# Graph layer: dense pieces regrouped and shifted, second-layer units and next transposes placed behind the block of sums

### What does this kernel compute?

```python
xn = layernorm(x)
# edges: per destination a softmax over its edges, 4 heads of 64
alpha = sum(q[dst] * k[src]) / sqrt(64); a = exp(alpha - segment_max(alpha)[dst])
gnn = segment_sum(a * v[src], dst) / segment_sum(a, dst) + x1 @ Ws + bs
# mix: linear attention (folded into one 256x256 product), layernorm, MLP of 768
x1 = xn + attention(xn)
mix = x1 + gelu(layernorm(x1) * g + b @ w_fc1 + b_fc1) @ w_fc2 + b_fc2
x = x + gnn + mix
x = x + experts(layernorm(x))
```

### Which lines change?

The eight pieces of a dense group are numbered from half group 3 on (`SHIFT`), the pieces are regrouped (first-layer pairs in pieces 3, 4, 5; second-layer units in 4, 5, 6, 7), the second layer and the transposes of the next group run behind the block of sums, and VectorE's last addition runs right behind the scores. The core of the diff (waits and counts as they are, unless shown):

```diff
+    SHIFT = 3
+    def dense(c, m):
+        return m * (U // PIECES) + (c - SHIFT) // PIECES, (c - SHIFT) % PIECES
+    FC1 = {3: (0, 1), 4: (2, 3), 5: (4, 5)}
+    FC2 = {4: (0,), 5: (1,), 6: (2, 3), 7: (4, 5)}
...
 # SyncE
-                if p == 4 and (not known or g < NG):
+                if p == 3 and (not known or g < NG):
                     sp.wait_ge(sem("m_hT_ps"), g + 1)
...
 # ScalarE
-                if p == 0:
-                    act.wait_ge(sem("m_T_ps"), g + 1)
-                    act.activation(halves(m_T[:, :], n), halves(bank(6), n), ACT.Copy).then_inc(sem("m_T_sb"), 1)
-                if p == 1:
+                if p == 0:
                     act.wait_ge(sem("m_var"), g + 1)
...
-                if p == 3:
+                if p == 2:
                     act.wait_ge(sem("m_hT_ps"), g + 1)
...
-                if p in (4, 5, 6):
-                    for f in (2 * (p - 4), 2 * (p - 4) + 1):
+                if p in FC1:
+                    for f in FC1[p]:
...
+                if p == 7 and nxt:
+                    mix_turned(g + 1, nxt)
...
 # TensorE
+            def mix_turn(g, n):
+                pe.wait_ge(sem("m_xn_in"), g * 16 + 16)
+                if not isinstance(g, int) or g >= 1:
+                    pe.wait_ge(sem("gelu"), g * NM)
+                for t in range(n):
+                    for i in range(NF):
+                        last = pe.transpose(bank(6, i * TG * P + t * P, i * TG * P + (t + 1) * P), m_xn[:, t * D + i * P:t * D + (i + 1) * P], ident[:, :])
+                last.then_inc(sem("m_T_ps"), 1)
...
-                if p == 1:
+                if p == 0:
                     pe.wait_ge(sem("m_T_sb"), g + 1)
...
-                if p == 3:
+                if p == 2:
                     pe.wait_ge(sem("m_z"), g + 1)
...
-                if p in (5, 6, 7):
-                    pe.wait_ge(sem("gelu"), g * NM + 2 * (p - 4))
+            def mix_after(g, p, n, nxt):
+                if p in FC2:
+                    pe.wait_ge(sem("gelu"), g * NM + (FC2[p][-1] + 1))
                     pe.wait_ge(sem("m_var"), g + 1)
                     for t in range(n):
-                        for f in (2 * (p - 5), 2 * (p - 5) + 1):
+                        for f in FC2[p]:
...
+                if p == 7 and nxt:
+                    mix_turn(g + 1, nxt)
...
                 if not known or 0 <= i - LAG < NHF:
                     gather_up(i - LAG, (c - LAG) % U, place, AC if known and i == LAG else 4)
+                if not known or 0 <= g < NG:
+                    mix_after(g, p, TG, 1 if known and g == NG - 1 else TG)
...
 # VectorE
-                if p == 0 and (not isinstance(g, int) or g >= 1):
-                    mix_out(g - 1, TG)
-                if p == 1:
+                if p == 0:
                     dve.wait_ge(sem("x1_ps"), g + 1)
...
-                if p == 2:
+                if p == 1:
                     dve.wait_ge(sem("m_std"), g + 1)
...
-                if p == 4:
+                if p == 3:
                     dve.wait_ge(sem("m_sx_in"), g * 16 + 16)
...
-                if p == 5:
+                if p == 4:
...
                     scores(i, c, k(0))
+                g, p = dense(c, m)
+                if p == 0 and (not known or 1 <= g <= NG + 1):
+                    mix_out(g - 1, 1 if known and g == NG + 1 else TG)
```

More of the change, by code:

```diff
@@ L71, in gps_layer_kernel @@
     assert NW % 7 == 0 and NW == NG * TG + 1 and NE == 8 and NG2 % 2 == 0 and NHF % CH == 0 and KP % CH == 0 and U % PIECES == 0
-    assert TURNS * U // PIECES == NG and (NG + 1) * PIECES < NHF and CS * H <= P
+    assert TURNS * U // PIECES == NG and (NG + 1) * PIECES + SHIFT < NHF and CS * H <= P
     HI = HT // (2 * G)
@@ L505, in step @@
                     idx_load(m * 2 + (b + 1), 1 - b)
-                g, p = m * (U // PIECES) + c // PIECES, c % PIECES
-                if known and g > NG + 1:
+                g, p = dense(c, m)
+                if known and (g < 0 or g > NG + 1):
                     return
@@ L817, in halves, with mix_turned, mix @@
                 return t.rearrange("p (k a) -> p k a", k=NF)[:, :, 0:n * P]
-            def mix(g, p, n):
+            def mix_turned(g, n):
+                act.wait_ge(sem("m_T_ps"), g + 1)
+                act.activation(halves(m_T[:, :], n), halves(bank(6), n), ACT.Copy).then_inc(sem("m_T_sb"), 1)
+            def mix(g, p, n, nxt):
                 if p == 0:
-                    act.wait_ge(sem("m_T_ps"), g + 1)
-                    act.activation(halves(m_T[:, :], n), halves(bank(6), n), ACT.Copy).then_inc(sem("m_T_sb"), 1)
-                if p == 1:
                     act.wait_ge(sem("m_var"), g + 1)
                     act.activation(m_rs[:, 0:n], m_rs[:, 0:n], ACT.Sqrt).then_inc(sem("m_std"), 1)
-                if p == 3:
+                if p == 2:
                     act.wait_ge(sem("m_hT_ps"), g + 1)
@@ L831, in mix @@
                     ins.then_inc(sem("m_hT_sb"), 1)
-                if p in (4, 5, 6):
-                    for f in (2 * (p - 4), 2 * (p - 4) + 1):
-                        act.wait_ge(sem("fc1_ps"), g * (NM // 2) + (p - 3))
+                if p in FC1:
+                    for f in FC1[p]:
+                        act.wait_ge(sem("fc1_ps"), g * (NM // 2) + (p - 2))
                         act.activation(m_gT[:, f * TG * P:f * TG * P + n * P], bank(6, f % 2 * TG * P, f % 2 * TG * P + n * P), ACT.Gelu,
                                        bias=m_col[:, 2 * NF + f:2 * NF + f + 1]).then_inc(sem("gelu"), 1)
+                if p == 7 and nxt:
+                    mix_turned(g + 1, nxt)
             def sum_keys(j, cj):
@@ L872, in step @@
                     act.activation(segD[:, :], segD[:, :], ACT.Exp).then_inc(sem("ex_made"), 1)
-                g, p = m * (U // PIECES) + c // PIECES, c % PIECES
-                if not known or g < NG:
-                    mix(g, p, TG)
+                g, p = dense(c, m)
+                if not known or 0 <= g < NG:
+                    mix(g, p, TG, 1 if known and g == NG - 1 else TG)
                 elif g == NG:
-                    mix(g, p, 1)
+                    mix(g, p, 1, 0)
             act.wait_ge(sem("acc_zero"), 1)
+            mix_turned(0, TG)
             for c in range(U):
@@ L1127, in mix @@
                     last.then_inc(sem("m_hT_ps"), 1)
-                if p in (4, 5, 6):
+                if p in FC1:
                     pe.wait_ge(sem("fc_in"), 32)
                     pe.wait_ge(sem("m_hT_sb"), g + 1)
-                    if p > 4:
-                        pe.wait_ge(sem("gelu"), g * NM + 2 * (p - 4))
-                    for f in (2 * (p - 4), 2 * (p - 4) + 1):
+                    if p > 3:
+                        pe.wait_ge(sem("gelu"), g * NM + 2 * (p - 3))
+                    for f in FC1[p]:
                         for i in range(NF):
@@ L1218, in step @@
                     gather_up(i - LAG, (c - LAG) % U, place, AC if known and i == LAG else 4)
+                if not known or 0 <= g < NG:
+                    mix_after(g, p, TG, 1 if known and g == NG - 1 else TG)
+                elif g == NG:
+                    mix_after(g, p, 1, 0)
             pe.wait_ge(sem("acc_zero"), 5)
             spread_q(0, 0, windows_of(0))
+            mix_turn(0, TG)
             for c in range(U):
@@ L1548, in mix @@
             def mix(g, p, n):
-                go, state = chained("mchain", g * 6 + {1: 0, 2: 3, 4: 4, 5: 5}.get(p, 6))
+                go, state = chained("mchain", g * 6 + {0: 0, 1: 3, 3: 4, 4: 5}.get(p, 6))
                 three = lambda t: t[:, 0:n * D].rearrange("p (t d) -> p t d", d=D)
                 brow = lambda row: row.unsqueeze(1).broadcast_to([P, n, D])
-                if p == 0 and (not isinstance(g, int) or g >= 1):
-                    mix_out(g - 1, TG)
-                if p == 1:
+                if p == 0:
                     dve.wait_ge(sem("x1_ps"), g + 1)
@@ L1694, in step @@
                     mix(g, p, 1)
-                elif g == NG + 1 and p == 0:
-                    mix_out(NG, 1)
             dve.wait_ge(sem("acc_zero"), 4)
```

### What did one profiled run look like?

How to read it: one execution, slowest core, us unless ns; L and a number is a source line. 1 busy time by engine, 2 the same in 40 slices (tenths; PEclk the granted TensorE clock), 3 DMA queues, 4 the chain that set the end, 5 groups by cost and what they waited for, 6 DMA issues and landing times. The chain is left out here.

```text
span 3004.8 us, 55260 instructions
## 1 busy us (share of the span) xinstructions
PE 2600.7 (87%) x15697; PEld 2172.3 (72%) x15698; DVE 2228.2 (74%) x4394; ACT 1548.0 (52%) x3173; POOL 980.8 (33%) x891
## 2 busy tenths in 40 slices
PE   2286999788888988888988988966999999999999
PEld 1165555476766766676766766745999999999999
DVE  4898222389988888888888988966777777777775
ACT  0021111055655555565656656646666666666665
POOL 0140000376666666665666666720000000000000
PEclk9599999899999999999999999977999999999999
DMA  5120232476666666666666666640000000000000
GB/s 156 30 87 0 89 105 100 169 224 194 193 188 184 185 179 195 183 182 190 190 186 179 196 180 190 193 150 17 15 14 14 14 14 14 14 14 14 14 13 10
DMA packets 190005, 336.05 MB, mean 112 GB/s; under 512 B 31456, under 2 KB 129008, under 8 KB 189766
## 3 DMA queue, kind: packets, MB, share of 16 engines
q0 software_dynamic: 67104, 219.09, 24.4%
q1 hardware_dynamic: 116378, 108.11, 11.7%
q10 hardware_dynamic: 6316, 6.40, 0.8%
HBM read 293.81 MB, written 40.48 MB: 111 GB/s over the span
## 5 line engine op out<-in xcount | busy, mean ns | idle before, releaser
L750 POOL DMA_INDIRECT ring<-kv_rows,idx x832 | 926.8, 1114 | 860.3 <-DMA idx<-src_cols 378.4
L1278 PE MATMUL ps<-f_split,e_up 128*128 128x256 f32 (+1 forms) x3200 | 595.5, 286 | 3.5 <-DVEq L1813 1.3
L922 ACT ACTIVATE f_more<-ps,e_rest 128x256 f32<-128x256 f32 (+1 forms) x800 | 402.3, 553 | 278.5 <-PE ps L1278 276.8
L1162 PE MATMUL ps<-nodes,ohT 128*128 x1664 | 423.8, 399 | 110.2 <-issue 61.8
L1278 PEld LDWEIGHTS ps<-f_split,e_up 128*128 128x128 f32 x3200 | 498.2, 192 | 17.4 <-issue 8.0
L1162 PEld LDWEIGHTS ps<-nodes,ohT 128*128 128x128 f32 x1664 | 318.7, 198 | 200.3 <-issue 155.9
L1278 PE MATMUL ps<-f_split,e_low 128*128 128x256 f32 (+1 forms) x1600 | 452.8, 283 | 0.0
L1173 PE MATMUL ps<-ring 128*128 128x260 f32 x1664 | 451.0, 418 | 0.0
L1783 DVE TENSOR_TENSOR f_split<-f_more,f_split 128x512 fp32r<-128x512 f32 (+1 forms) x400 | 272.7, 682 | 229.2 <-ACT f_split L927 221.9
L1173 PEld LDWEIGHTS ps<-ring 128*128 128x128 f32 x1664 | 320.1, 203 | 44.5
L1278 PEld LDWEIGHTS ps<-f_split,e_low 128*128 128x128 f32 x1600 | 307.1, 192 | 0.0
(11 more groups left out here) (308 smaller groups left out, 3501.2 us busy)
## 6 DMA issues: line engine op xcount, KB each, us to landing
relq<-rel_rows SPq DMA_DIRECT2D x208, 128.0 KB, 3.8
ring<-kv_rows,idx POOLq DMA_INDIRECT x832, 4.1
kv_rows<-work SPq DMA_DIRECT2D x49, 256.0 KB, 2.0
xn_rows<-nodes SPq DMA_DIRECT2D x1, 6272.0 KB, 21.7
sx_rows<-work SPq DMA_DIRECT2D x49, 128.0 KB, 1.7
nodes<-in_x_dram ACTq DMA_DIRECT2D x4, 1536.0 KB
work<-in_x_dram SPq DMA_DIRECT2D x48, 128.0 KB, 2.1
m_xn<-xn_rows SPq DMA_DIRECT2D x24, 256.0 KB
```

The source lines that it names most:

```text
L750: pool.indirect_dma_start(out=kvh(c)[:, g, 0:2 * D], out_offset=None, in_=kvD, in_offset=bass.IndirectOffsetOnAxis(ap=idx[c // KP][:, s:s ...
L922: ins = act.activation(f_whole[l][:, m * T2 * P:m * T2 * P + n * P], bank(2 * l + e % 2, m * T2 * P, m * T2 * P + n * P), ACT.Relu, bias=e ...
L1162: last = pe.matmul(ps[:, 2048 + D * g:2048 + D * (g + 1)], ohT[c % 2][:, g * P:(g + 1) * P], nodes[:, ds(win[g] * AC + HG * AC, D)], start ...
L1278: last = pe.matmul(bank(2 * l + e % 2, m * T2 * P, m * T2 * P + n * P), e_parts[l][w][:, e, i, m * P:(m + 1) * P], src_[a][:, i * T2 * P:i ...
```

### What were the times without the change?

| what | value |
|---|---|
| time, median of 3 runs | 3008.4 us (3008.09 to 3009.42) |
| the profiled execution's own time | 3006.49 us |
| its span | 3004.8 us |
| TensorE busy | 2600.7 us (87%) |
| VectorE busy | 2228.2 us (74%) |
| ScalarE busy | 1548.0 us (52%) |
| GpSimd busy | 980.8 us (33%) |
| mean granted clock of TensorE | 0.959 |

### What was expected?

TensorE and VectorE were taken to run in lockstep, neither the bound in every half group. 24 groups by -1.0 us gave -24, the loop turns +14, so about -10 us: 2998 us, range 2962 to 3030.

### Faster or slower?

The edit cost 0.92% of the run time.

The changed kernel takes 3038.1 us (median of 8 runs, 3032.6 to 3042.2) against 3008.7 us before (8 runs). The ratio is 1.0092, 95% interval 1.0078 to 1.0106: slower by 0.9%. The ratios here are worked out over all the runs and differ by up to 0.0015 from the quotient of the two medians. The prediction was 2998 us with a range up to 3030.

The account below looks back on a forecast made before the run.

Parts of the forecast that it names:

- the way back of the loop: Turn of the loop body, where TensorE becomes critical: up to 2 us more, seven times, +14 us in the sum.
- evening out the heavy steps: Edge stage: 5.7 us of second-layer products and 0.6 us of transposes per group, moved behind the sums, spread heavy steps.
- the new chain: Dense group: last second-layer unit, transposes, spreading, first product, then VectorE's sum and statistics; VectorE waits some 1.5 us twice.
- 1.0 us off each of the 24 groups: Dense groups of the edge stage: each 1.0 us shorter, -24 us in the sum.
- the slow block of sums: After light steps, 3.69 us instead of 2.0; if its extra 1.7 us goes, the group is 1.5 us shorter.
- The prediction's other case: The slow block only moves to the two light steps behind the first product; the group stays as long as before.
- the shift is hidden at the ends: Tail of the edge stage: three half groups more of dense work, hidden, so no time added.
- The strongest case on the other side: Clock drop stays, chain costs 1 us per group: 3022 us likelier, 3040 at most; chance of slower 0.35.

### Why was the prediction wrong?

**The outcome and its cause.** The change made the kernel 0.92% slower (ratio 1.0092, interval 1.0078 to 1.0106; 3038 us against 3009). The main cause is a pair that was moved to the end of a dense group: TensorE's transposes for the next group behind the block of sums, and ScalarE's copy of them queued ahead of that engine's work for the next half group. ScalarE stood up to 5.6 us for the transposes, and 1.9 us of sum keys and the copy of the softmax weights lay behind; VectorE waited up to 2.12 us for the weights, 24 times, 49.5 us in all. With only ScalarE's copy put behind the copy of the weights, the kernel took 3011.6 us, as long as the kernel before (ratio 0.9995). With only the transposes (0.6 us of TensorE per group) put ahead of the sums, it took 2999.2 us (0.9957). With all second-layer units ahead as well it took 2992.6 us (0.9947), whose interval overlaps the last.

The traces show where each kernel gained and lost. A group is eight half groups; the way back of the loop is the step in which the end of the loop body leads to its start, six times, and its cost is what a group that begins there takes beyond the others (us, one trace each):

| kernel | group | way back costs | ratio |
|---|---|---|---|
| before | 54.6 | 4.1 | 1 |
| changed | 54.7 | 6.0 | 1.0092 |
| changed, ScalarE's copy later | 53.6 | 6.7 | 0.9995 |
| changed, only the transposes ahead of the sums | 53.7 | 4.5 | 0.9957 |
| changed, the transposes and the last unit ahead | 53.6 | 4.3 | 0.9955 |
| changed, all second-layer units and the transposes ahead | 53.4 | 6.5 | 0.9947 |
| changed, pieces shifted by 7 half groups and not 3 | 54.4 | 4.2 | 1.0004 |

**A queue waits as a whole.** The Trainium skill says it in "TensorE: Matmul & The Clock Gate", section "Architectural detail": ScalarE and VectorE work strictly first in, first out. The trace agrees: the sum keys needed nothing from the transposes and started at 1212.95, right behind the copy that had waited for them until 1212.46.

**Right: that evening out the heavy steps helps.** The prediction said that heavy first- and second-layer steps made VectorE wait, and light ones TensorE. Six of eight steps became 6.1 to 6.7 us long where they had been between 5.5 and 8.0, and the regrouping and shift without anything behind the sums gained 0.5%. That this gain comes from the evening out is argued: no run has the one without the other.

**Wrong: the new chain, where the failed step lies.** The prediction named the chain last second-layer unit, transposes, spreading of the queries, first product, statistics, put two waits of about 1.5 us of VectorE on it, and still took 1.0 us off each of the 24 groups. The wait for the last unit was 1.71 us. The second was 2.12 us and not for TensorE but for ScalarE, whose copy of the softmax weights the prediction left out of the sum: it stood at nothing without a reason. The wait for the first product was hidden under it, and came out at 1.49 us when ScalarE's was taken away. The two steps behind the last unit took 16.1 us where they had taken 11.3. So the 1.0 us off each group was in truth 0.1 us put on. In the kernels without this wait the group did become 0.9 to 1.1 us shorter, as forecast.

**Wrong: the slow block of sums.** The forecast of 1.0 us less lay between two cases of the prediction: the half-speed block, 3.69 us in place of 2.0, goes, or it only moves. It moved to the new light steps (3.30 us at 1225), and came more often: in all 21 groups of the seven turns, where it had come in 15. TensorE was idle there as it had been before: gaps of 0.91, 1.34 and 2.24 us lie ahead of it. The prediction's other case, the block moves and the group is as long as before, came true in its time (54.7 us), but this is in part luck: its walk did not have ScalarE's wait in it. With that wait taken away the block still came in 13 of 21 groups, and the group took 53.6 us.

**Near in size, open in cause: the way back of the loop.** The prediction put it at up to 2 us more, seven times, since TensorE has no slack there now. It cost 2.0 us more (6.0 against 4.1), but six times, 12 of the 16.3 us that the loop took longer. With the pieces shifted by 7 half groups and not 3, which puts the way back behind the first product, it cost 4.2 us, the loop took 17.9 us less, and the kernel 3012.4 us (ratio 1.0004), though VectorE's wait for ScalarE stayed. So a second change takes the whole slowdown away as well; the two weren't tried together, and nothing says that they add. That the place alone sets the cost is not shown: at the unchanged place it fell to 4.5 us with the transposes ahead of the sums, and TensorE's stand there from 4.2 to 4.7 us in most turns to 2.9 to 3.5. Why, stays open.

**Wrong: that the shift is hidden at the ends.** The prediction took the dense work left over at the end as hidden and had no term for the start. The first 25 half groups took 5.3 us longer and the last 14 took 4.7. At the start the dense pieces had run in steps that have no block of sums yet, and the shift took three such steps from them; that is argued from the order of the code, and the start took 155 to 160 us in every kernel with a shift, against 153.2. The end was at 84.8 us with all units ahead and at 85.6 with ScalarE's copy later, against 85.1 before, so its 4.7 us are not the shift's.

**The range.** 2962 to 3030 missed 3038 by 8 us. The strongest case on the other side was given as 3022, at most 3040, outside the range itself; the time fell there. Its own terms, 24 times 1 us and 14 us, make 38 us and so 3046, not 3040.

### What carries over to other kernels?

When a producer's work is put later in one engine's queue, look at every engine whose queue holds the consumer: an early consumer blocks all that stands behind it, and the price is read from what those instructions release, not from the idle time of the waiting engine. Put a small consumer either behind the other engine's urgent work or move its producer ahead; here 0.6 us of transposes decided over 1.35% of the time, some 41 us: 1.0 us in each of 24 groups, 1.5 us at each of six ways back of the loop, and the rest at the ends and not traced to a cause. A wait that a trace shows is an upper bound for what its removal brings, as the next chain may end right behind it: 2.12 us here gave 0.63 in its own step, and 1.1 in the group.

### What did the runs show of the hardware?

- At each of the six ways back of the loop TensorE stood with nothing to wait for that the profile shows ("issue"): 4.9 to 5.5 us before, 4.2 to 4.7 after, and once only 3.05. Its first spreading then ran slowly, at 3.4 to 3.8 us and not 1.9 to 2.0 (the granted clock was 0.54 over the 3.67 us from 1406.03 in the kernel before, near the lower level of 1.2 GHz). Behind the stand of 3.05 us it ran at full speed, at a granted clock of 1.00:

```profile
912.32 1.99 PE L1180 MATMUL ps<-nodes,ohT 128*128 x8 [3.05 <-issue]
...
1422.40 3.64 PE L1180 MATMUL ps<-nodes,ohT 128*128 x8 [4.49 <-issue]
```

- The Trainium skill, "Advanced Engine Details and Errata", section "Control Flow Timing", gives about 108 ns for a compare-and-branch; the stand of 4.2 to 5.5 us is 40 to 50 times that, and what fills it no run here shows.
- The granted clock fell after light steps in both kernels: the block of sums at the second light step took 3.69 us before, at a granted clock of 0.53 from 1310.45 to 1314.10, and 3.30 us after, at 0.59 from 1225.15 to 1228.40, at another place of the group. Full speed is 2.0 us. An idle gap of TensorE that costs nothing by itself was followed by 1.3 to 1.7 us lost to the clock a step later.
